# The second attention of an eight-core image kernel: key maxima kept in two adjacent banks and reduced by one VectorE instruction, scores one tile ahead

## The diff under test

In the second attention the scores get two banks, and are made one tile ahead and no longer two. The value sums move to banks 2 and 3, and the ring has banks 4 to 7. The two products of a unit go to two adjacent banks of the ring, and VectorE takes both in one instruction over 128 x 2 x 512, which releases both together by a counter of units. Where a pair of tiles makes two units, in the first eight pairs of the first chunk, each tile now makes the two products of one unit. The other users of the ring take one bank that is not part of a unit under way.

```diff
--- before.py
+++ after.py
@@ -61,14 +61,14 @@
 
 
 
-RINGS = (4, 5, 7), (5, 6, 7)
-HOLDS = {"max": 3, "queries": 5, "row": 4, "den": 4, "spread": 6}
-SBANKS = (0, 1, 2)
-SUMS = (3, 4)
+RINGS = (4, 5, 7), (4, 5, 6, 7)
+HOLDS = {"max": 4, "queries": 6, "row": 5, "den": 5, "spread": 7}
+SBANKS = (0, 1)
+SUMS = (2, 3)
 
 
 TILES = NKT
-SAHEAD = 2
+SAHEAD = 1
 TSLOTS = 2 * SLOTS
 TAKE_AT, ROUND_TILE = 1, 2
 
@@ -103,6 +103,13 @@
         return [(cg + 1, 2 * p), (cg + 1, 2 * p + 1)]
     later, v = divmod(p + AHEAD, MXC)
     return [(cg + 1 + later, v)] if cg + 1 + later < base + LCH else []
+
+
+def products_at(cg, p, t):
+
+
+    units = steps_at(cg, p)
+    return [(*units[t], e) for e in (1, 0)] if len(units) == HV else [(*u, 1 - t) for u in units]
 
 
 def ring_order():
@@ -136,10 +143,10 @@
     yield "queries", LCH + 1
     for cg in range(LCH, 2 * LCH):
         for p in range(PAIRS):
-            for e in (1, 0):
-                for to, v in steps_at(cg, p):
-                    yield "max", to, v, e
-                if p == 0 and e == 1 and cg + 2 < 2 * LCH:
+            for t in range(HV):
+                for unit in products_at(cg, p, t):
+                    yield "max", *unit
+                if p == 0 and t == 0 and cg + 2 < 2 * LCH:
                     yield "queries", cg + 2
             if cg > LCH:
                 if p == DENOMINATOR_AT[1]:
@@ -158,15 +165,26 @@
 
 
 
-    n = len(RINGS[0])
-    places, newest, maxima, products, turn, until = {}, [None] * n, [0] * n, [0] * n, 0, [0] * n
+    n = max(map(len, RINGS))
+    places, newest, maxima, products, turn, until, kept = {}, [None] * n, [0] * n, [0] * n, 0, [0] * n, set()
     for key in ring_order():
         at_end = key[0] in ("den", "spread", "out") and key[1] % LCH == LCH - 1
         if len(key) > 1 and key[1] >= LCH:
-            b = n - 1 if at_end else min(range(n), key=lambda i: until[i])
+
+            last = len(RINGS[1]) - 1
+            if key[0] == "max" and key[3] == 1:
+                pairs = [i for i in range(last) if not kept & {i, i + 1}]
+                b = min(pairs, key=lambda i: (max(until[i], until[i + 1]), until[i] + until[i + 1]))
+                kept |= {b, b + 1}
+            elif key[0] == "max":
+                b = places[(*key[:3], 1)][0] + 1
+                kept -= {b - 1, b}
+                until[b - 1] = turn + HOLDS["max"]
+            else:
+                b = last if at_end else min(set(range(last + 1)) - kept, key=lambda i: (until[i], -i))
             until[b] = turn + (2 if key == ("queries", LCH + 2) else 1) * HOLDS[key[0]]
         else:
-            b = n - 1 if at_end else turn % n
+            b = len(RINGS[0]) - 1 if at_end else turn % len(RINGS[0])
             until[b] = turn + HOLDS["max"]
         turn += 1
         if key[0] == "max":
@@ -465,13 +483,14 @@
         k_32, diff_32, diff_hi, diff_ready = sem("k_32"), sem("diff_32"), sem("diff_hi"), sem("diff_ready")
         q_ready = sem("q_ready")
         proj_taken = sem("proj_taken")
-        max_ready = [sem(f"max_ready{b}") for b in range(len(RINGS[0]))]
-        max_taken = [sem(f"max_taken{b}") for b in range(len(RINGS[0]))]
+        max_ready = [sem(f"max_ready{b}") for b in range(len(RINGS[1]))]
+        max_taken = [sem(f"max_taken{b}") for b in range(len(RINGS[1]))]
         fm_ps = [sem(f"fm_ps{i}") for i in range(3)]
         fm_taken = [sem(f"fm_taken{i}") for i in range(3)]
         fm_used = sem("fm_used")
         rm_step = sem("rm_step")
         max_final = sem("max_final")
+        units_taken = sem("units_taken")
         ident_ready = sem("ident_ready")
         mrow_ready = sem("mrow_ready")
         shift_ready = sem("shift_ready")
@@ -1027,6 +1046,8 @@
 
 
                 kind, cg = key[0], key[1] if len(key) > 1 else 0
+                if kind == "max" and cg >= LCH:
+                    return units_taken, (cg - LCH - 1) * MXC + key[2] + 1
                 if kind == "max":
                     return max_taken[ring[key][0]], ring[key][2]
                 spread = (rden_ready, (cg + 1) * QPARTS) if cg < LCH else (scaled, cg + 1)
@@ -1204,9 +1225,9 @@
                         pe.matmul(ps[side(half), bank, :], KH[side(t), at(p * KT + C * half, C)], QA[side(t), cg % QBUF, :],
                                   start=True, stop=True).then_inc(tile_scores, 1)
 
-                def maxima_of(cg, p, e):
-
-                    for to, v in steps_at(cg, p):
+                def maxima_of(cg, p, t):
+
+                    for to, v, e in products_at(cg, p, t):
                         if v == 0:
                             pe.wait_ge(q_ready, to + 1)
                         kc, qt = divmod(v, QT)
@@ -1260,7 +1281,7 @@
                         p, t = divmod(i, HV)
                         if begin + i + SAHEAD < LCH * TILES:
                             scores(begin + i + SAHEAD)
-                        maxima_of(cg, p, 1 - t)
+                        maxima_of(cg, p, t)
                         if i > 0 or not first:
                             values_of(begin + i - 1)
                         if i == 0 and cg < 2 * LCH - 2:
@@ -1573,13 +1594,25 @@
                 dve.tensor_reduce(mxp[:, cg % 2, qt, at(HV * kc + e, 1)], bank_of("max", cg, v, e), AX.X,
                                   ALU.max).then_inc(max_taken[b], 1)
 
+            def take_unit(cg, v):
+
+
+                kc, qt = divmod(v, QT)
+                places = [ring["max", cg, v, e] for e in range(HV)]
+                for b, _, _, n in places:
+                    dve.wait_ge(max_ready[b], n)
+                lo = min(RINGS[1][b] for b, _, _, _ in places)
+                dve.tensor_reduce(mxp[:, cg % 2, qt, at(HV * kc, HV)], ps[:, lo:lo + HV, :], AX.X, ALU.max).then_inc(units_taken, 1)
+
             def final_max(cg):
 
                 if cg < LCH:
                     dve.wait_ge(max_final, cg)
-                for v, e in ((MXC - 2, 1 if cg < LCH else 0), (MXC - 1, 0), (MXC - 1, 1)):
-                    b, _, n, _ = ring["max", cg, v, e]
-                    dve.wait_ge(max_taken[b], n)
+                    for v, e in ((MXC - 2, 1), (MXC - 1, 0), (MXC - 1, 1)):
+                        b, _, n, _ = ring["max", cg, v, e]
+                        dve.wait_ge(max_taken[b], n)
+                else:
+                    dve.wait_ge(units_taken, (cg - LCH) * MXC)
                 dve.wait_ge(mrow_ready, cg)
                 if cg < LCH:
                     dve.tensor_reduce(mx[:, :], mxp[:, cg % 2], AX.X, ALU.max).then_inc(mx_ready, 1)
@@ -1598,9 +1631,8 @@
                         for e in range(HV):
                             take_max(to, v, e)
                 else:
-                    for e in (1, 0):
-                        for to, v in steps_at(cg, p):
-                            take_max(to, v, e)
+                    for to, v in steps_at(cg, p):
+                        take_unit(to, v)
 
             def attend0():
                 def query_remainders(cg):
```

## What the kernel has to compute

```python
# x: 2 x 64 x 96 x 96, N = 9216 pixels, K = 8, 32 value channels
f = jnp.einsum('kc,bcn->bkn', Wf, xf) + bf[None, :, None]
g = jnp.einsum('kc,bcn->bkn', Wg, xf) + bg[None, :, None]
h = jnp.einsum('kc,bcn->bkn', Wh, xf) + bh[None, :, None]
s = jnp.einsum('bki,bkj->bij', f, g)
A = jax.nn.softmax(s, axis=-1)
o = jnp.einsum('bcj,bij->bci', h, A)
o = jnp.einsum('kc,bcn->bkn', Wv, o) + bv[None, :, None]
x = gamma * o + x
```

## Where the time went without the edit

| | |
|---|---|
| median time | 2577.75 us (3 runs, 2575.87 to 2799.92) |
| profiled execution | 2577.69 us, span 2575.9 us |
| PE busy | 2404.6 us (93%) |
| DVE busy | 2283.0 us (89%) |
| ACT busy | 1563.0 us (61%) |
| POOL busy | 1189.9 us (46%) |
| chain that ended last | PE 32%, DVE 6%, issue 2%, ACT 1% |

### Its profile

The page is one execution under the profiler, slowest core; times in us unless marked ns, Lnnn a source line. Parts: engine busy times, 40 slices in busy tenths (PEclk is TensorE's granted clock), DMA queues, the critical chain, the costliest instruction groups (busy, mean ns, idle before and its releaser), DMA issues. The chain is left out here.

```text
span 2575.9 us, 61787 instructions; the slowest of 8 cores (2571.2 to 2575.9 us)
## 1 busy us (share of the span) xinstructions
PE 2404.6 (93%) x25727; PEld 1218.9 (47%) x25727; DVE 2283.0 (89%) x3704; ACT 1563.0 (61%) x2367; POOL 1189.9 (46%) x811
## 2 busy tenths in 40 slices
PE   6899999999999999999996876999999999999997
PEld 2333333333333333333333542776667766676686
DVE  6899999999999999999997968999999998999952
ACT  4455555555555555555562325888778887788884
POOL 4587887887787787888884740000000000000000
PEclk7999999999999999999996996999999999999997
DMA  2000000000000000000000000000000000000000
GB/s 59 1 1 1 1 1 1 1 1 1 1 1 1 1 1 1 1 1 1 1 2 1 1 1 1 3 2 2 3 2 3 2 3 2 3 2 3 3 2 10
DMA packets 1608, 8.39 MB, mean 3 GB/s; under 512 B 304, under 2 KB 816, under 8 KB 1200
## 3 DMA queue, kind: packets, MB, share of 16 engines
q1 hardware_dynamic: 1040, 3.00, 0.4%
q10 hardware_dynamic: 288, 1.44, 0.2%
HBM read 3.80 MB, written 0.59 MB: 2 GB/s over the span
## 5 line engine op out<-in xcount | busy, mean ns | idle before, releaser
L1573 DVE TENSOR_REDUCE mxp<-ps 128x1 f32<-128x512 f32 x2448 | 1577.3, 685 | 126.8 <-PE ps L1215 64.6
L755 ACT ACTIVATE probs<-ps 128x1024 f32<-128x1024 f32 x648 | 632.1, 1022 | 515.3 <-PE ps L1138 515.0
L1227 PE MATMUL ps<-probs,arena 64*64 64x256 f32 x10368 | 833.4, 378 | 1.4 <-ACT dsum L847 1.4
L841 ACT ACTIVATE probs<-ps 128x512 f32<-128x512 f32 x1296 | 705.5, 599 | 142.4 <-PE ps L1204 131.4
L1097 PE MATMUL ps<-probs,arena 128*64 128x512 f32 x2592 | 627.4, 605 | 0.0
L1227 PEld LDWEIGHTS ps<-probs,arena 64*64 64x64 f32 x10368 | 531.7, 133 | 107.3 <-issue 9.8
L602 POOL TENSOR_TENSOR acc<-acc,probs 128x592 f32<-128x592 f32 (+1 forms) x288 | 436.1, 1514 | 197.4 <-ACT probs L755 196.0
L602 POOL TENSOR_TENSOR acc_odd<-acc_odd,probs 128x592 f32<-128x592 f32 (+1 forms) x288 | 504.5, 1752 | 5.4 <-ACT probs L755 4.8
L1215 PE MATMUL ps<-arena,QA 64*64 64x512 f16 x2448 | 474.8, 381 | 31.2 <-DVE tmp L1526 18.4
L1204 PE MATMUL ps<-QA,arena 64*64 64x512 f16 x2592 | 499.5, 378 | 1.4 <-ACT QA L834 1.3
L1559 DVE TENSOR_TENSOR acc<-acc,probs 128x432 f32<-128x432 f32 (+1 forms) x612 | 454.9, 743 | 3.8
(11 more groups left out here) (200 smaller groups left out, 1392.2 us busy)
## 6 DMA issues: line engine op xcount, KB each, us to landing
X<-image SPq DMA_DIRECT2D x3, 768.0 KB, 13.6
par<-params ACTq DMA_DIRECT2D x1, 1168.5 KB, 14.0
out_dram<-arena SPq DMA_DIRECT2D x4, 144.0 KB, 2.0
par<-params ACTq DMA_DIRECT2D x1, 235.5 KB, 7.6
arena<-X SPq DMA_DIRECT2D x2, 24.0 KB, 1.8
```

The source lines that it names most:

```text
L755: act.activation(probs[:, n % SLOTS, :], S[n % 2], ACT.Exp).then_inc(probs_ready, 1)
L841: act.activation(tprobs[:, g % TSLOTS, :], ps[:, SBANKS[g % len(SBANKS)], :], ACT.Exp).then_inc(tile_probs, 1)
L1227: mm = pe.matmul(ps[side(half), SUMS[r], 0:QC // 2], VX[side(r), i, :], tprobs[side(r), g % TSLOTS, at(half * QC // 2, QC // 2)], start=i ...
L1573: dve.tensor_reduce(mxp[:, cg % 2, qt, at(HV * kc + e, 1)], bank_of("max", cg, v, e), AX.X, ALU.max).then_inc(max_taken[b], 1)
```

## A guess before measuring

TensorE was taken as the pacer, at 1.30 us a pair. Stalls of about 7 us a chunk less 1.9 us of old waits gave about 5 us over some 17 chunks, 85 us: 2663 us, range 2610 to 2715.

## On the chip

Run time went up by 2.7%.

| | before | after |
|---|---|---|
| two fastest executions, us | 2575.87, 2577.75 | 2646.01, 2646.51 |
| median of all five, us | 2799.92 | 2876.27 |
| profiled execution, us | 2577.69 | 2646.51, span 2644.7 |

Ratio 1.0271, 95% interval 1.0246 to 1.0296: slower.

What follows compares the result with a forecast made beforehand.

Steps and rivals of the forecast that it cites:

- Main cause: Second attention's ring: one bank held makes free pairs share the previous unit's bank; TensorE stalls near 1.0 us.
- Count of the waits: Ring overlaps per chunk: two units after queries, denominators and spread each, one or two after the row; about 7 us.
- The shorter look-ahead costs little: Second attention's scores: 0.39 us plus an exponential of 0.54 us fit into the 1.30 us between a bank's uses.
- The old waits: TensorE's existing waits before the products, 27.3 us over 14 to 15 chunks, 1.9 us each, deducted from the new stalls.
- VectorE's gain: Fused takes: about 1218 ns replaces 2 x 687 ns, 0.16 us less a unit, on an engine not the pacer.

## Afterwards

### Why the prediction came out as it did

It forecast a slower kernel, 2663 us in 2610 to 2715, because TensorE would wait for pairs of banks. The kernel is slower by 2.7%: 2646 us in its two fastest executions, about 70 us more where 85 were forecast. The median of all five executions, 2876 us, lies above the range; the kernel before stands at 2800 us by that measure. Direction and main mechanism held. The term for the shorter look-ahead failed, and two others were mis-sized.

**Main cause: held.** (The times from here on are medians over cores and not those of the slowest core: the kernel before takes 2572 us and the changed one 2641.9 us.) In the changed kernel eight units in a chunk, laid on a bank of the unit before, wait until one 1.22 us instruction has taken both banks. With every bank kept where it is, but taken and released one by one, the kernel took 2578.0 us and not 2641.9: 64 us of the 70. With both released together after two short takes it took 2588.5 us, so 53 of the 64 us come from the length and late start of the fused take and 10.5 from the joint release alone. Holding one bank four units longer, so that four more units a chunk overlap, with no work added, cost another 74 us.

The Trainium skill, "PSUM — Partial Sum Buffer", section on bank collisions, says "Semaphore-guard PSUM by bank × quadrant". The changed kernel guards coarser than that, with one count for both banks of a unit, and the trace shows such a wait: a product held until 1990.66 by the take of two banks that began at 1989.38. No run here lets two engines into one bank at once, so what the rule protects from was not seen.

**Count of the waits: held; their size: missed.** "About 7 us a chunk" came from seven or eight overlaps of 1.0 us. The placement has eight, but over about 16 chunks the 64 us are 4 us a chunk, 0.5 us each. Only a unit whose first product meets a busy bank, with no other work in between, pays in full (1.15 us each with the longer hold). One that moves a bank down waits at its second product only, which came 0.47 us late (0.26 us of it idle time in the trace). Where an overlap lies counts too. There are two behind each of the queries, the spread, the denominators and the row of maxima; against the kernel with single releases a chunk grew by 1.5, 1.6, 0.6 and 0.1 us at these places. That other work of TensorE in between hides the cheap ones fits, and was not tried by itself. The prediction priced all of them as the worst.

**"The shorter look-ahead costs little": this step failed.** The prediction put this term at nothing. With two banks for scores, one tile ahead, and nothing else of the change, the kernel took 2599.0 us against 2572.2, 27 us. The step compared 0.39 + 0.54 us with the 1.30 us of steady tiles, and looked at no other place. Half of the loss, 0.7 of 1.5 us a chunk, lies behind the row of maxima, where ScalarE also copies the shift row: 0.47 and 0.60 us between two exponentials. The rest lies behind the spread (0.4 us) and the denominators (0.3 us), and why it costs there stays open.

**The old waits: half right.** The prediction took the 1.9 us a chunk that TensorE already idled before these products as going away entirely, about 32 us in all. In the changed kernel the wait for the scaling of the spread stayed (15.7 us of idle time in 800 us, where it had been 15.4); those for the denominators and the queries left the list of the largest waits. What the fourth bank gave, with its placement and with each bank taken by itself, was 21 us: 2578.0 against 2599.0 us with the scores' part alone. What it gives without pairs stays open: two kernels with bank 4 added to the ring's list (2599.5 and 2599.1 us) never used a fourth bank, as their layout counts the three banks of the first attention's ring.

**What made the sum come out: luck.** The prediction's terms are 119 us of overlaps (7 us in 17 chunks), 32 us given back by old waits, and nothing for the look-ahead, 87 us that it rounds to 85. The parts measured are 64 us for the overlaps (53 for the fused take and 10.5 for the joint release), 21 us given back and 27 us for the look-ahead: about 70. So 55 us too many on the overlaps met 27 us that were left out and 11 us too many given back.

**VectorE's gain: half of what was forecast, and worth nothing.** Forecast was 0.16 us less a unit, from the lengths of single instructions, which measure 2 x 687 - 1224 = 150 ns. But six short takes in a row took 3.67 us and not six times 687 ns, so VectorE's busy time fell by 45.4 us (2283.0 to 2237.6), 0.074 us for each of 612 units. It turned into idle time before the takes, which rose from 60.0 to 153.5 us in 800 us. The Trainium skill, "VectorE: DVE Perf Modes", section on the TRN2 errata, gives 120 + FD cycles at 0.96 GHz for an operation that reads PSUM, an estimate of 658 and 1192 ns for 512 and 1024 columns. The traces show 687 and 1224, 29 and 32 ns above it.

### What to carry to other kernels

In a ring between two engines, count what an instruction holds and when it lets go, not only what it costs: a fused take over two buffers waits for the later one and frees both at its end. Where the taking engine has idle time, its shorter total buys nothing, and the late release goes to the engine that sets the pace. Take the gain of fusing from the pitch of back-to-back instructions, not from the length of one. A buffer added to a list does nothing while another line counts them, so look in the layout whether it is used. Price a shorter look-ahead over a whole period of the consumer, its busiest points above all, not in its steady stretch.

### What the runs showed of the hardware

- A reduction of 128x512 from PSUM lasts 687 ns and one of 128x2x512 over two adjacent banks 1224 ns. But neighbours on VectorE overlap: six of 128x512 in a row took 3.67 us. Fusing two into one took 0.074 us a unit off the engine's busy time, half of the 150 ns between the lengths.
- With waits of about 1 us in every chunk TensorE's granted clock stayed at 1.00, its level of 2.4 GHz, from 1600 to 2500 us of the changed kernel, as in the kernel before; none of the loss there is clock.
